# A Perceiver layer on one core: products and projections moved up in the head, one exponential behind the next pair's copies, and identity products redistributed in the routing

## Chip, cores and metric

One core of a Trainium2 chip runs the whole kernel. The metric is the device time of one execution in microseconds (us). All tensors are float32 unless said otherwise.

## What is computed

Three layers in a row on x (64 sequences of 32 tokens, width 128), each on the layer-normed x and added to it: a cross attention over a context of 257 rows per sequence (16 heads of 8), a self attention over the 32 tokens with 8 heads and a compressed key and value, and a mixture of 8 experts of which every token uses the 2 with the largest router value.

```python
x = x + xattn(ctx, ctx, _layernorm(x), Wv, Wk, Wq, Wo, bo)
x = x + attn(_layernorm(x), W_dkv, W_uk, W_uv, W_dq, W_uq, W_qr, W_kr, W_out, ...)
x = x + ffn(_layernorm(x), w_router, w_gate, w_up, w_down)
# xattn, per sequence and head
attn = softmax((query @ Wq.T) @ (keys @ Wk.T).T / 8 ** 0.5)
out = (attn @ (values @ Wv.T)) @ Wo.T + bo
# ffn: two largest of softmax(x @ w_router.T), their weights scaled to sum 1
out = sum_over_two_experts(weight * (silu(x @ gate.T) * (x @ up.T)) @ down.T)
```

## The kernel before

x is held as X, 16 tiles of 128 rows by 128 columns. Every engine has its own program, written out by hand in the order in which it is to run; semaphores tie the programs together. An engine runs its own program strictly in order. There is no scheduler.

**Head.** VectorE norms x into XL, tile by tile (L600). TensorE waits for the identity matrix I128, multiplies it five times with itself (`keep_busy(5, 5)`; such products write to a bank that nobody reads), projects the last context row of all sequences (L920), then, for each group n of four tiles: `turn_x(n)` transposes them (L913), ScalarE copies them to XLT (`normed_out`, L406), TensorE multiplies by Wq (`project_queries`, L917), and ScalarE scales the result back into XL (`scale_queries`, L409). All 16 tiles are through before the first sequence's context is projected to keys and values (`project`, L942 and L943), which ScalarE copies into KV (`keys_and_values`, L422). GpSimd subtracts the last context row from each context first (`shift_context`, L301), masks the queries by head (`mask_queries`, L290) and adds the bias bo to X (L338).

**Cross attention.** 64 steps, one per sequence: scores (L951), maxima on VectorE (L620), exponentials on ScalarE (L430), transposes (L958), weighted values (L971). The contexts are projected three steps ahead. Before step 0 TensorE also makes the absorbed weights of the second attention (`absorb`, L929 and L933), which VectorE copies to WA and Wvo; the second score product waits for that.

**Second attention.** Two tiles make a pair; there are 8 pairs in a software pipeline. For pair n: normed tiles xl (L464), transposed (L1016), projected (`queries_and_keys`, L1026), softplus on ScalarE and VectorE (L474, L479, L689), rotation on VectorE for pairs 0 and 1 and on GpSimd for the others (`rotated`, L361 to L368), then transposes of the rotated queries and keys (`turn_queries`, `turn_keys`, L1039, L1048), copied by ScalarE to XT (L489) and KB (L496), score products (L1061), VectorE's centring of the scores (L722 to L729), the exponential on ScalarE (`softmax_exp`, L502), VectorE's transpose of it (L734), weighted values (L1072) and the output projection (L1087). The second four queries' transposes go to the same bank as the first, so they wait for its copy. `queries_and_keys(n)` waits for the softplus of the pair before.

**Routing and experts.** After the third norm, TensorE transposes the rows (L1080) and multiplies by the router (L1130, `route`). VectorE picks the two largest per token in two batches (`two_largest`), ending in MK. Behind it stand, on TensorE, L1141 to L1145 (counts and places), `keep_busy(12, 0)`, and the listing product of 32 pieces (L1153), piece by piece behind VectorE's SA (L834). Its result gives the addresses of the gathers on GpSimd, whose first tiles start the experts (L1168, L1176).

## Time and profile before

| | us |
|---|---|
| three timed executions | 444.79, 445.99, 447.88; median 445.99 |
| profiled execution, whole | 444.27 |
| its span | 442.4 |
| TensorE busy (4106 products) | 395.7 |
| VectorE, ScalarE, GpSimd busy | 317.5, 312.5, 231.3 |

Times of rows are counted from the start of the span. Lines with an L are those of the kernel before. PE is TensorE, DVE VectorE, ACT ScalarE, POOL GpSimd, SP the engine that issues most transfers. A float32 product is two passes, so two instructions in the trace; a transpose is one.

### The profile page before, as it was taken

The numbers are of one execution on the slowest core, as the hardware profiler recorded it, in microseconds if no ns is written. First come the engines' busy times: TensorE is split into PE (matmuls) and PEld (weight loads), VectorE is DVE, ScalarE is ACT, GpSimd is POOL, SyncE is SP. The second block draws the span as 40 slices with busy tenths as digits, with TensorE's granted clock in tenths as the row PEclk, the third lists the DMA queues.
The fourth block names the chain that finished last, engine by engine and source line by source line (L and its number), as shares of the span: only waits on it lengthen the run. The fifth ranks groups of instructions, "written<-read, shape, count | busy, mean of one in ns | idle before, by whom it ended". The sixth has DMA issues, their size and how long they took to land. (4 is left out here: it accounts for less than half of the span.)

```text
span 442.4 us, 13987 instructions
## 1 busy us (share of the span) xinstructions
PE 395.7 (89%) x4106; PEld 317.0 (72%) x4106; DVE 317.5 (72%) x939; ACT 312.5 (71%) x892; POOL 231.3 (52%) x445
## 2 busy tenths in 40 slices
PE   2889999999999999999997859998887999999930
PEld 2467777777777777777765646677687999999930
DVE  5567887888888888878875675888975565555636
ACT  4478888898888898888886676743214777777524
POOL 0735656556556556566542156782004777775530
PEclk9999999999999999999999998999958999999995
DMA  6234333321333111111000000000200221111026
GB/s 179 75 85 136 102 89 90 100 85 45 96 89 92 45 36 46 37 36 47 25 3 1 0 1 0 3 1 1 96 1 25 56 55 50 54 50 45 30 74 242
DMA packets 21201, 25.67 MB, mean 58 GB/s; under 512 B 4464, under 2 KB 17712, under 8 KB 21040
## 3 DMA queue, kind: packets, MB, share of 16 engines
q1 hardware_dynamic: 18688, 21.04, 16.3%
q0 software_dynamic: 2048, 4.20, 3.2%
q8 instruction: 18, 0.29, 0.3%
q14 instruction: 15, 0.12, 0.1%
q10 hardware_dynamic: 432, 0.02, 0.1%
HBM read 21.05 MB, written 4.19 MB: 57 GB/s over the span
## 5 line engine op out<-in xcount | busy, mean ns | idle before, releaser
L430 ACT ACTIVATE PR<-PS,nmax 128x257 f32<-128x257 f32 x256 | 118.0, 474 | 25.6 <-DVE nmax L620 25.5
L620 DVE TENSOR_REDUCE nmax<-PS 128x1 f32<-128x257 f32 x256 | 91.0, 417 | 36.3 <-PE PS L951 36.3
L958 PE MATMUL PS<-I,PR 128*128 128x128 f32 x512 | 66.4, 273 | 0.0
L1168 PE MATMUL PS<-XGT,GU 128*128 (+1 forms) x468 | 59.8, 279 | 0.0
L958 PEld LDWEIGHTS PS<-I,PR 128*128 128x128 f32 x512 | 58.0, 141 | 0.3 <-issue 0.3
L1168 PEld LDWEIGHTS PS<-XGT,GU 128*128 128x128 f32 x468 | 56.6, 196 | 0.0
L306 POOL TENSOR_TENSOR O<-OM 128x64 f32<-128x64 f32 x64 | 20.4, 319 | 67.1 <-DVE OM L640 67.1
L378 POOL DMA_INDIRECT XG<-x_table,IDX x32 | 30.7, 959 | 44.6 <-DVE IDX L850 35.2
L430 ACT ACTIVATION_READ_ACCUMULATOR PR<-PS,nmax 128x1 f32 x256 | 52.0, 203 | 0.0
L951 PE MATMUL PS<-KV,QM 32*128 32x257 f32 x512 | 45.8, 427 | 1.9 <-ACT PR L430 1.2
L301 POOL TENSOR_TENSOR CR<-CR,CL 128x256 f32<-128x256 f32 x64 | 39.2, 614 | 10.1 <-DMA CR<-ctxT 10.1
L625 DVE COPY PT<-PS 128x512 f32<-128x512 f32 x64 | 43.4, 679 | 0.0
L971 PE MATMUL PS<-PT,KV 128*32 128x128 f32 x1024 | 41.3, 279 | 2.2 <-ACT PT L435 2.2
L382 POOL DMA_INDIRECT y_table<-YA,IDY x32 | 31.3, 978 | 19.0 <-DVE YA L883 13.8
L971 PEld LDWEIGHTS PS<-PT,KV 128*32 128x32 f32 x1024 | 24.1, 109 | 23.3 <-issue 23.0
L422 ACT ACTIVATE KV<-PS 128x512 f32<-128x512 f32 x64 | 39.2, 613 | 1.6 <-PE PS L943 1.6
L942 PE MATMUL PS<-WvS,CR 128*128 128x128 f32 x256 | 39.2, 276 | 0.9 <-ACT KV L422 0.8
L435 ACT ACTIVATE PT<-PS 128x512 f32<-128x512 f32 x64 | 38.9, 607 | 1.2 <-PE PS L958 1.2
L943 PE MATMUL PS<-CR,WkS 128*128 128x256 f32 x128 | 38.2, 380 | 0.0
L951 PEld LDWEIGHTS PS<-KV,QM 32*128 32x128 f32 x512 | 20.1, 182 | 23.7 <-ACT PR L430 18.6
L297 POOL TENSOR_TENSOR RI<-BM,rinv 128x128 f32<-128x128 f32 x64 | 25.5, 399 | 20.6 <-DVE rinv L630 19.8
L942 PEld LDWEIGHTS PS<-WvS,CR 128*128 128x128 f32 x256 | 33.7, 191 | 2.1 <-issue 2.1
(192 smaller groups left out, 755.4 us busy)
## 6 DMA issues: line engine op xcount, KB each, us to landing
CR<-ctxT SPq DMA_DIRECT2D x64, 128.0 KB, 2.1
WE<-w_experts SPq DMA_DIRECT2D x8, 576.0 KB, 3.8
Y<-y_table SPq DMA_DIRECT2D x4, 512.0 KB, 4.9
NAMES<-lanes SPq DMA_DIRECT2D x1, 1288.0 KB, 6.1
X<-x SPq DMA_DIRECT2D x4, 256.0 KB, 4.3
x_table<-xe SPq DMA_DIRECT2D x4, 256.0 KB, 2.8
out<-X SPq DMA_DIRECT2D x4, 256.0 KB, 2.3
XG<-x_table,IDX POOLq DMA_INDIRECT x32, 2.6
```

Of the source, the lines that this page charges most:

```text
L301: g.tensor_tensor(CR[:, j, :], CR[:, j, :], bc(CL[:, bass.ds(k, 1)], [128, 2 * KC]), ALU.subtract).then_inc(shifted, 1)
L422: a.activation(KV[:, j, :, 0:2 * KC], bank[6][:, :].rearrange("p (c n) -> p c n", c=2), ACT.Copy).then_inc(kv_copied, 1)
L430: a.activation(PR[:, j % 2, gr, 0:S], src, ACT.Exp, bias=bias, accum_out=rsum[:, j % 2, gr:gr + 1]).then_inc(exped, 1)
L435: a.activation(PT[:, 1, :], bank[5][:, :], ACT.Copy).then_inc(pt_act, 1)
L620: v.tensor_reduce(nmax[:, gr:gr + 1], bank[gr][:, 0:S], AX.X, ALU.max, negate=True).then_inc(max_ready, 1)
L625: v.tensor_copy(PT[:, 0, :], bank[4][:, :]).then_inc(pt_dve, 1)
L942: t.matmul(bank[6][:, D * ch + 2 * KC:D * ch + 2 * KC + D], CR[:, j % 4, KC * ch:KC * ch + KC], WvS[:, :], start=True, stop=True)
L943: t.matmul(bank[6][:, 0:2 * KC], WkS[:, :], CR[:, j % 4, :], start=True, stop=True).then_inc(kv_proj, 1)
L951: t.matmul(bank[gr][:, 0:S], QM[rows, j % 4, :, :].rearrange("p h q -> p (h q)"), KV[rows, j % 4, 0, :], start=True, stop=True).then_inc(s ...
L958: ins = t.transpose(bank[4 + ch][:, 128 * gr:128 * gr + 128], PR[:, j % 2, gr, KC * ch:KC * ch + KC], I128[:, :])
L971: ins = t.matmul(bank[7][32 * gr:32 * gr + 32, 384:512], KV[:, j, 1, KC * ch + 32 * gr:KC * ch + 32 * gr + 32], PT[:, ch, 128 * gr:128 * g ...
L1168: ins = t.matmul(bank[bk][:, 128 * n:128 * n + 128], GU[:, s % WRING, half + 128 * n:half + 128 * n + 128], XGT[:, bass.ds(tile_of(s, own) ...
```

## The change

Four edits, all in the written order of the engines' programs.

1. Head. GpSimd first zeroes OT (a tile that is not used until later), and TensorE multiplies OT by itself 16 times before it waits for the identity. Context 0 is projected between queries 0 and the transposes of group 2, context 1 between queries 2 and queries 3; ScalarE's copies stand accordingly. GpSimd does the shifts of contexts 1 to 3 only behind the whole first norm (`ln_out`), the mask of sequence 0 ahead of the shift of context 3.
2. Second attention. In the iteration n = 1 ScalarE does the exponential of pair 1 behind the copies of pair 2's turned queries and keys, not ahead of them.
3. Routing. 14 identity products in place of 5 stand between the last router product and L1141.
4. Routing. 8 identity products in place of 12 stand between L1145 and L1153.

```diff
--- before.py
+++ after.py
@@ -166,6 +166,7 @@
         rot_step, rot_act = sem("rot_step"), sem("rot_act")
         absorbed, absorbed_out = sem("absorbed"), sem("absorbed_out")
         wqr_in = sem("wqr_in")
+        warm_zeroed = sem("warm_zeroed")
         qm_ready, kv_proj, kv_copied = sem("qm_ready"), sem("kv_proj"), sem("kv_copied")
         scores, max_ready, exped, sums_inv = sem("scores"), sem("max_ready"), sem("exped"), sem("sums_inv")
         shifted, last_zeroed, o_shifted = sem("shifted"), sem("last_zeroed"), sem("o_shifted")
@@ -319,20 +320,24 @@
                     shift_context(k + 4, j, unit + 1)
                 if not isinstance(k, int) or k >= 1:
                     sum_heads(k - 1, (j - 1) % 4, unit - (j == 0))
+            g.memset(OT[:, :], 0.0).then_inc(warm_zeroed, 1)
             g.memset(KV[:, :, 0, S - 1:S], 0.0).then_inc(last_zeroed, 1)
             g.wait_ge(in_last, 16)
-            for j in range(4):
-                shift_context(j, j, 0)
+            shift_context(0, 0, 0)
             g.wait_ge(in_wqk, 96)
             g.wait_ge(in_rot, 48)
             for n in range(3):
                 g.tensor_tensor(CKB[:, n, :, 128:132], bc(BM[:, :].unsqueeze(1), [128, 2, 4]),
                                 bc(BM[:, :].unsqueeze(1), [128, 2, 4]), ALU.mult).then_inc(b["zeroed"], 1)
+            g.wait_ge(ln_out, T)
+            for j in range(1, 3):
+                shift_context(j, j, 0)
             g.wait_ge(q_scaled, 1)
             g.wait_ge(last_copied, 1)
-            for j in range(4):
+            mask_queries(0, 0)
+            shift_context(3, 3, 0)
+            for j in range(1, 4):
                 mask_queries(j, j)
-            g.wait_ge(ln_out, T)
             for n in range(4):
                 s = slice(4 * n, 4 * n + 4)
                 g.tensor_tensor(X[:, s, :], X[:, s, :], bc(boB[:, :].unsqueeze(1), [128, 4, D]), ALU.add).then_inc(x_biased, 1)
@@ -410,16 +415,21 @@
                              scale=XD ** -0.5).then_inc(q_scaled, 1)
             a.wait_ge(last_proj, 1)
             a.activation(VL[:, :], bank[6][:, 0:B], ACT.Copy).then_inc(last_copied, 1)
-            normed_out(0)
-            for n in range(1, 4):
-                normed_out(n)
-                scale_queries(n - 1)
-            scale_queries(3)
             def keys_and_values(k, j):
                 a.wait_ge(kv_proj, k + 1)
                 if counts(k - 3):
                     a.wait_ge(pv_done, k - 3)
                 a.activation(KV[:, j, :, 0:2 * KC], bank[6][:, :].rearrange("p (c n) -> p c n", c=2), ACT.Copy).then_inc(kv_copied, 1)
+            normed_out(0)
+            normed_out(1)
+            scale_queries(0)
+            keys_and_values(0, 0)
+            normed_out(2)
+            scale_queries(1)
+            normed_out(3)
+            scale_queries(2)
+            scale_queries(3)
+            keys_and_values(1, 1)
             def exps(k, j):
                 if counts(k - 1):
                     a.wait_ge(p_turned, 2 * k - 2)
@@ -439,8 +449,6 @@
                 turned_copy(k)
                 if not last or k + 3 < B:
                     keys_and_values(k + 3, (j + 3) % 4)
-            for k in range(2):
-                keys_and_values(k, k)
             exps(0, 0)
             keys_and_values(2, 2)
             for k in range(4):
@@ -509,14 +517,14 @@
             for n in range(-4, PAIRS):
                 if n == 0:
                     root_inverse(a, AT_2B, 2, EARLY, T)
-                if n == 1:
-                    softmax_exp(1)
                 if 0 <= n + 1 < PAIRS:
                     turned_queries(n + 1, 0)
                     if n == 0:
                         softmax_exp(0)
                     turned_keys(n + 1)
                     turned_queries(n + 1, 1)
+                if n == 1:
+                    softmax_exp(1)
                 if n + 4 == PAIRS - 1:
                     a.wait_ge(b["shift"], 2)
                 if 0 < n + 4 < PAIRS:
@@ -902,6 +910,9 @@
                 v.tensor_tensor(X[:, s, :], X[:, s, :], Y[:, s, 1, :], ALU.add).then_inc(c["out"], 1)
         @block.tensor
         def _(t):
+            t.wait_ge(warm_zeroed, 1)
+            for m in range(16):
+                t.matmul(bank[5][:, 0:128], OT[:, :], OT[:, :], start=True, stop=True)
             t.wait_ge(in_ident, 16)
             def keep_busy(n, bk):
                 for m in range(n):
@@ -919,10 +930,8 @@
             t.wait_ge(in_wqk, 96)
             t.matmul(bank[6][:, 0:B], WvS[:, :], CL[:, :], start=True, stop=True).then_inc(last_proj, 1)
             turn_x(0)
-            for n in range(1, 4):
-                turn_x(n)
-                project_queries(n - 1)
-            project_queries(3)
+            turn_x(1)
+            project_queries(0)
             def absorb():
                 t.wait_ge(in_attn, 16 * 4)
                 for h in range(NH):
@@ -988,8 +997,12 @@
                 turn(k, j, 1)
                 if not last or k + 3 < B:
                     project(k + 3, j + 3, unit)
-            for k in range(2):
-                project(k, k, 0)
+            project(0, 0, 0)
+            for n in range(2, 4):
+                turn_x(n)
+                project_queries(n - 1)
+            project(1, 1, 0)
+            project_queries(3)
             t.wait_ge(q_scaled, 4)
             t.wait_ge(last_zeroed, 1)
             score(0, 0)
@@ -1134,7 +1147,7 @@
                 route(n)
             turn_rows_of(3)
             route(3)
-            keep_busy(5, 0)
+            keep_busy(14, 0)
             flat = lambda ap: ap.rearrange("p t e -> p (t e)")
             t.wait_ge(in_moe, 16 * 3)
             t.wait_ge(c["chosen"], 2)
@@ -1143,7 +1156,7 @@
             t.wait_ge(c["tot_out"], 1)
             t.matmul(bank[5][:, 0:128], TOT[:, :], parts["places_before"], start=False, stop=True)
             t.matmul(bank[6][:, 0:E - 1], TOT[:, :], parts["starts"], start=True, stop=True).then_inc(c["placed"], 1)
-            keep_busy(12, 0)
+            keep_busy(8, 0)
             for q in range(N2):
                 if q in (0, 4, 8, 16, 24):
                     t.wait_ge(c["steps"], (0, 4, 8, 16, 24).index(q) + 1)
```

TensorE's program from its start. Before; the names are the identity I, the context products (CR, WvS, WkS), transposes of XL, and projections of queries (XLT, WqS):

```order
L908 MATMUL PS<-I 128x128 x5
L920 MATMUL PS<-CL,WvS 128x64
L913 MATMUL PS<-I,XL 128x128 x8
L917 MATMUL PS<-XLT,WqS 128x512
L913 MATMUL PS<-I,XL 128x128 x4
L917 MATMUL PS<-XLT,WqS 128x512
L913 MATMUL PS<-I,XL 128x128 x4
L917 MATMUL PS<-XLT,WqS 128x512 x2
L942 MATMUL PS<-WvS,CR 128x128 x2
L943 MATMUL PS<-CR,WkS 128x256
L942 MATMUL PS<-WvS,CR 128x128 x2
L943 MATMUL PS<-CR,WkS 128x256
```

All projections of queries stand ahead of all context products. TensorE's program from its start in the changed kernel, with the same names and OT for the zeroed tile:

```order
L915 MATMUL PS<-OT 128x128 x16
L919 MATMUL PS<-I 128x128 x5
L931 MATMUL PS<-CL,WvS 128x64
L924 MATMUL PS<-I,XL 128x128 x8
L928 MATMUL PS<-XLT,WqS 128x512
L951 MATMUL PS<-WvS,CR 128x128 x2
L952 MATMUL PS<-CR,WkS 128x256
L924 MATMUL PS<-I,XL 128x128 x4
L928 MATMUL PS<-XLT,WqS 128x512
L924 MATMUL PS<-I,XL 128x128 x4
L928 MATMUL PS<-XLT,WqS 128x512
L951 MATMUL PS<-WvS,CR 128x128 x2
```

The 16 products on OT are new at the top, and the context products (L951 and L952 after, L942 and L943 before) of sequence 0 stand ahead of the transposes of groups 2 and 3, those of sequence 1 ahead of the last projection of queries.

GpSimd's program in the head, before (CR is the context shift, CKB small masks, QM the masked queries, X the bias):

```order
L322 MEMSET KV 128x4
L301 ISA
L301 TENSOR_TENSOR CR<-CR,CL 128x256 x4
L329 TENSOR_TENSOR CKB<-BM 128x2x4 x3
L290 TENSOR_TENSOR QM<-XL,HM 128x128 x4
L338 TENSOR_TENSOR X<-X,boB 128x512 x4
```

The four shifts stand in one piece. GpSimd's program in the head of the changed kernel:

```order
L323 MEMSET OT 128x128
L324 MEMSET KV 128x4
L302 ISA
L302 TENSOR_TENSOR CR<-CR,CL 128x256
L330 TENSOR_TENSOR CKB<-BM 128x2x4 x3
L302 TENSOR_TENSOR CR<-CR,CL 128x256 x2
L291 TENSOR_TENSOR QM<-XL,HM 128x128
L302 TENSOR_TENSOR CR<-CR,CL 128x256
L291 TENSOR_TENSOR QM<-XL,HM 128x128 x3
L343 TENSOR_TENSOR X<-X,boB 128x512 x4
```

Three of the four shifts moved behind CKB (and, by the new wait in the diff, behind the whole first norm), and one mask moved between them; the bias keeps its place at the end.

ScalarE's program in the iteration n = 1 of the second attention, before (SE is the exponential, XT and KB the copies of pair 2, xl the next norm, EX and LG its softplus):

```order
L502 ACTIVATE SE<-SD 128x512
L489 ACTIVATE XT<-PS 128x4x4x32
L496 ACTIVATE KB<-PS 64x256 x2
L489 ACTIVATE XT<-PS 128x4x4x32
L464 ACTIVATE xl<-X,shift,rstd 128x128 x2
L474 ACTIVATE EX<-PS 128x576
L479 ACTIVATE LG<-EX 128x576
```

The exponential stands ahead of all copies for pair 2. ScalarE's program in the same iteration of the changed kernel:

```order
L497 ACTIVATE XT<-PS 128x4x4x32
L504 ACTIVATE KB<-PS 64x256 x2
L497 ACTIVATE XT<-PS 128x4x4x32
L510 ACTIVATE SE<-SD 128x512
L472 ACTIVATE xl<-X,shift,rstd 128x128 x2
L482 ACTIVATE EX<-PS 128x576
L487 ACTIVATE LG<-EX 128x576
```

SE moved from ahead of the first XT to behind the second, and stands directly ahead of xl.

## Rows read from the trace of the kernel before

**Rows 1.** The page, part 2: granted clock of TensorE, tenths, 40 slices of 11 us
```profile
PEclk9999999999999999999999998999958999999995
```

**Rows 2.** Timeline: start us, us, engine, line, operation, operands, count [idle before, its releaser]
```profile
7.93 2.51 PE L908 MATMUL PS<-I 128*128 128x128 f32 x10 [7.93 <-DMA I<-ident]
...
10.08 5.43 DVE L600 TENSOR_SCALAR XL<-X,mean,rstd 128x128 f32<-128x128 f32 x16 [0.53 <-ACT rstd L236]
...
10.95 2.42 POOL L301 TENSOR_TENSOR CR<-CR,CL 128x256 f32<-128x256 f32 x4 [10.11 <-DMA CR<-ctxT]
...
13.78 1.92 PE L917 MATMUL PS<-XLT,WqS 128*128 128x512 f32 x2
...
17.54 2.03 PE L917 MATMUL PS<-XLT,WqS 128*128 128x512 f32 x4
...
17.86 4.93 POOL L338 TENSOR_TENSOR X<-X,boB 128x512 f32<-128x512 f32 x4
...
19.41 0.61 PE L942 MATMUL PS<-WvS,CR 128*128 128x128 f32 x4
...
22.27 0.72 PE L951 MATMUL PS<-KV,QM 32*128 32x257 f32 x8
...
24.17 1.11 PE L929 MATMUL PS<-ukT,uqT 64*64 64x32 f32 x16
...
26.45 0.72 PE L951 MATMUL PS<-KV,QM 32*128 32x257 f32 x8 [0.58 <-DVE Wvo L661]
...
242.03 3.29 PE L908 MATMUL PS<-I 128*128 128x128 f32 x28
...
313.01 2.10 DVE L744 TENSOR_SCALAR xe<-X,mean,rstd 128x128 f32<-128x128 f32 x8
```

**Rows 3.** Chain of waits through pairs 1 and 2: start us, us, what
```profile
264.17 0.59 ACT XT L489
...
265.49 3.71 PE PS L1026 x8
...
271.82 0.60 PE PS L1039 x4
...
273.75 2.06 PE PS L1026 x8
```

**Rows 4.** Timeline, around pairs 0 to 3 of the second attention
```profile
257.01 1.41 POOL L361 TENSOR_TENSOR MC<-SPL,cosT 128x576 f32<-128x576 f32 x1 [6.39 <-DVE SPL L689]
...
260.68 0.80 POOL L368 TENSOR_TENSOR TT<-MS,MC 128x288 f32<-128x288 f32 x1
...
261.54 0.65 PE L1039 MATMUL PS<-I,TT 128*128 128x128 f32 x4 [0.49 <-POOL TT L368]
...
263.52 0.75 DVE L689 SCALAR_TENSOR_TENSOR SPL<-LG,PS 128x576 f32<-128x576 f32 x1
...
264.81 0.67 DVE L734 STREAM_TRANSPOSE PTb<-SE 128x512 f32<-128x512 f32 x1
```

**Rows 5.** Windows there: stretch, its length, busy us (instructions) by engine, granted clock
```profile
262.40:264.80 2.40, 0.01 (x1) 0.00 (x0) 2.37 (x4) 1.16 (x3) 0.45 (x1) 1.00 0.00 0
...
265.30:268.70 3.40, 3.40 (x8) 1.76 (x7) 0.18 (x1) 1.46 (x4) 3.27 (x4) 0.50 0.00 0
```

**Rows 6.** Timeline of the routing
```profile
320.98 2.48 PE L908 MATMUL PS<-I 128*128 128x128 f32 x10
...
324.70 0.77 PE L1141 MATMUL PS<-RC,MK 128*128 128x128 f32 x2 [1.25 <-DVE MK L803]
...
329.62 1.35 DVE L834 TENSOR_TENSOR SA<-NAMES,inner_b 128x512 bf16<-128x512 bf16 x3
...
331.14 4.09 PE L1153 MATMUL PS<-SV,SA 128*128 128x64 bf16 x32
```

**Rows 7.** Windows from the routing to the first expert tile
```profile
326.70:330.10 3.40, 3.40 (x17) 3.40 (x17) 2.90 (x11) 0.72 (x1) 0.00 (x0) 0.50 0.00 0
...
337.90:341.00 3.10, 0.34 (x2) 0.14 (x2) 0.91 (x5) 1.56 (x3) 2.19 (x4) 0.90 0.15 42
```

## The prediction

> **What bounds the kernel now.** I read the page first: the strip of TensorE's (PE's) granted clock [rows 1] has 9 nearly everywhere, and an 8 or a 5 at four places from slice 25 on: places where PE had stood or done little. Then the timeline of the first 30 us, the chain of waits, and the timeline and the windows around the dips. Three places matter.
>
> *The head.* Until the first score product at 22.27 nothing of the long loop runs; from there the 64 steps repeat unchanged. So what the head loses, the end loses. The reader is to see in [rows 2] that the early PE work goes at half pace: ten passes of the identity take 2.51 us (0.25 each, against 0.112 in a later run of 24 or 28), and the two 512-column passes at 13.78 take 1.92 against 2.03 for four at 17.54. The clock column says 1.00 there, but it has no record before 16.13; the durations show 1.2 GHz before it and 2.4 after it. VectorE's 16 XL tiles take 5.43 us, 0.34 each, where eight of the same operation take 2.10 (0.26) at 313.01. GpSimd's four context shifts (10.95 to 13.4) lie on top of them. Behind that PE does all projections of x (to 19.4), then two of the context (19.41 to 22.3), one after another.
>
> *Pairs 0 and 1 of the second attention.* In the chain of waits [rows 3] ScalarE waits at 263.6 for VectorE's centred scores of pair 1 before it copies the turned queries of pair 2 (264.17), though PE had those in place at 262.19 [rows 4]. PE stands from 262.4 to 264.8, the clock then drops, and the eight passes at L1026 take 3.71 us instead of 2.06 [rows 3, 5].
>
> *Routing.* The five identity products after the last router product are over at 323.46, and L1141 then waits 1.25 for the chosen tokens (MK) until 324.70. All of this and the twelve identities behind it go at half clock [rows 6, 7]; the listing product L1153 starts at 331.14 when they end, though VectorE's first columns of SA are there at about 330.0.
>
> **The change, part by part.**
>
> *Head, warming.* Sixteen products on a zeroed OT come ahead of the wait for the identity. The memset has no row of its size; it lies between 0 and the 0.6 of a context shift, which has twice its columns and reads too, so PE starts at 0.8 to 1.4. Cold they take 16 x 0.50 = 8.0 us and end at 9.4 at worst; where the clock rises half way they end near 7.5. The identity lands at 7.93, and its five products take 1.1 to 2.5. The first XL is not there before 10.35, so the warming costs between 0 and 1.5 us (both parts cold to the end), and as the clock rose at 330.1 under a run of the same product, I take 0. What it buys is the clock.
>
> *Head, VectorE.* With only one shift (0.6 us) under them, the sixteen XL take 16 x 0.26 = 4.2 plus 0.4 for the overlapped ones: done at 14.7 instead of 15.5, tile 7 at 12.6. A page has the reason (the Trainium skill, GPSIMD Engine Reference, Key points: GpSimd shares its SBUF interfaces with VectorE, and contends with instructions in a 2-port mode); the trace agrees, 0.34 against 0.26.
>
> *Head, order of PE and ScalarE.* At full clock, by [rows 2]: a projection of queries 0.9 to 1.0, a projection of a context 1.04 (19.41 to 20.45), four transposes 0.45 from start to next. From tile 7: turned 12.85; queries 0 to 13.8; context 0 to 14.8; turn 2 to 15.2; queries 1 to 16.1; turn 3 to 16.5; queries 2 to 17.4; context 1 (needs the copy of context 0, over at 15.4, and shift 1, about 15.5) to 18.4; queries 3 to 19.3. ScalarE's copies of 0.6 fit between (its last one of queries ends at 19.9, and that of context 1 at 20.4). The first score product stands at 19.95 instead of 22.27. Behind it: context 2 waits for the copy at 20.4, ends 21.5; the absorbed weights, VectorE's copy of Wvo and the second score follow as before, where that score stood 2.3 after the weights' start (24.17, 26.45): now 23.9. Gain 2.5. GpSimd is the next in line: shifts 1 and 2 to 16.0, four masks (some 0.4 each) and shift 3 to 18.1, the bias of X (4.93) to 23.1. VectorE needs it before its step 0, at 23.2 or later, so it hides, with 0.1 to 0.8 us to spare. Each further microsecond there would count.
>
> *Pairs.* The same instructions in another order (an XT copy or the exponential 0.6, the keys' two 0.75). ScalarE copies XT at 262.2 to 262.8, the keys to 263.6, and PE's second transposes run 262.85 to 263.5, the second XT at 263.6 to 264.2; then the exponential, 264.2 to 264.85, 0.6 later than before. VectorE took it up at 264.81 anyway (L734), so the delay costs 0.05. L1026 now waits for VectorE's SPL (263.52 + 0.75 = 264.3) instead of 265.3: gain 0.95. Next late is GpSimd's rotation of pair 3: its four operations took 257.01 to 261.48, 4.5 us [rows 4], so they end at 268.8; PE comes to them 2.1 (L1026) and the 2.6 that lay between 269.2 and 271.82 after 264.35, at 269.05, so that hides by 0.2. If the clock stays up, the 3.71 also becomes 2.1: a further 1.55, all in all 2.5. The rows of one execution show the dip; the runs behind the median need not all have had it. I take 0.95 + half of 1.55 = 1.7, ends 0.9 and 2.5.
>
> *Routing.* Nine more identities ahead of L1141, four fewer behind it. Where they stand, from 320.98, ten passes took 2.48: the clock is at half. Fourteen would take 14 x 0.496 = 6.9 us and end at 327.9, 3.3 after the tokens are chosen. If the clock rises under them, as it did at 330.1 under the twelve that stand behind L1145, say at 324 to 326.7, the rest take 0.22 each and they end between 325.7 and 327.3: a delay of 1.1 to 2.6. In return L1141 to L1145 (2.2 us) go in 1.4, and the eight behind in 1.8, so that L1153 waits for VectorE alone, whose first columns would have been ready at 330.0, 1.1 ahead of 331.14. Sum: delay 1.1 to 2.6, less 0.8, less 1.1: between -0.8 and +0.7; with the clock never rising 3.3 - 1.1 = +2.2. I take +0.5, since the row's own dip (it began in the stretch up to 320.9) sits near the bad end.
>
> *Sum.* 444.27 - 2.5 - 1.7 + 0.5 = 440.6 for an execution like the profiled one (span 442.4 and 1.9 around it). That one is 1.7 below the median 445.99; against the median it is **442.3**.
>
> **A rule against it.** Between 10.3 and 12.85 the new PE order has, besides one 64-column product, only eight transposes. In this trace the clock dropped at 265.3, after six transposes and 2.4 us without work, and again before 341, after 0.34 us of them in 3.1 [rows 5, 7]. The same can happen at 12 to 14 us in the head. Then queries 0 and context 0, and half of what follows, cost double for about 3.4 us, as at 265.3 to 268.7, which takes back 1.6: the first score at 21.6, gain 0.9 instead of 2.5. The Trainium skill has a rule for it (TensorE: Matmul & The Clock Gate, Part 4, PE-mode transpose: work in transpose mode does not count as PE-busy in the same way, and the full clock does not engage for it); by this rule the time would be 443.9, the first rival below.
>
> **Rivals.**
> 1. *The warmth is lost again in the head*, or a product of zeros does not bring it. For it: the two dips named. Against: here PE is never without work for more than some 0.3 us at a time, and queries 0, a full product of 512 columns, comes at 12.85. Head 0.9: 445.99 - 0.9 - 1.7 + 0.5 = 443.9.
> 2. *The pair's edit gives only its order*, 0.95, as its dip is rare or stays: 443.1.
> 3. *The identities hold up the routing* (the other side). Fourteen cold products end at 327.9, L1141 waits 3.3, and 2.2 arrive at the end. This decides the sign from the point where head and pairs together give less than 2.2; with 0.9 and 0.9 the time is 446.4. For it: the clock is low just there. Against: the clock rose at 330.1 under a run of twelve of the same product, before they were over [rows 6, 7].
> 4. *Better than the sum*: both dips gone for all executions and the routing 0.8 shorter: 445.99 - 2.5 - 2.5 - 0.8 = 440.2.
>
> **How the numbers follow.** Chances: the forecast 0.40, rival 1 0.22, rival 2 0.12, rival 3 0.08, rival 4 0.18. The range reaches from 439.6 (the fourth, 0.6 beyond it for the spread of the median) to 445.2, which leaves out half of the third and the far ends of the others, together 2 in 10. One per cent, about what a measurement of this kernel can tell from no change, is 4.5 us: below 441.5 lie all of rival 4, nearly half of the forecast's own spread (plus or minus 1.5) and a little of rival 2: 0.38. Above 450.5 would need more than rival 3: 0.04. The rest, 0.58, is within 1%.
>
> **What the next profile would show.** Head: identity passes at 0.112 by 8 us; XL over at 14.7; first score product at 20.0 (21.6 by rival 1, with queries 0 taking 1.9 for two passes). Second score at 23.9, waiting for Wvo, not for the bias. Pairs: second XT ahead of SE in ScalarE's order, L1026 of pair 4 about 1 us after the centred scores and in 2.1 us. Routing: end of the fourteen against the end of MK; L1153's start set by VectorE. The forecast is wrong in its first term if the score stands later than 20.5, in its second if the rotation on GpSimd or the clock holds PE, in its third if L1141 starts over 2.6 us after MK.

## The result and the profile after

| | before | changed |
|---|---|---|
| median, first comparison (4 runs each) | 445.39 us (443.58 to 447.88) | 439.4 us (438.76 to 440.6) |
| ratio, 95% interval | | 0.9864 (0.9832 to 0.9895) |
| median, measured again (20 and 9 runs) | 444.45 us | 441.2 us (438.65 to 443.54) |
| ratio, 95% interval | | 0.9896 (0.9859 to 0.9933) |
| profiled execution, and its span | 444.27 us, 442.4 us | 439.47 us, 437.6 us |

The changed kernel is faster by 1.4% in the first comparison and by 1.0% in the second; all its 13 runs together have a median of 440.5 us. Forecast were 442.3 us and a range from 439.6: the first comparison lies 2.9 us below the one and just below the other. Medians and ratios leave out one slow execution of the kernel before, of 1298 us.

The same six boundaries in both profiles give one stretch per part of the change. A runs from the start to the second group of score products, B to the first group of latent score products of the second attention, C from there to the third such group (pairs 0 and 1), D to the end of the last MK, E to the end of IDX (the addresses of the gathers; this is the routing), F to the first expert down-product (L1176 before), G to the end.

| us | A head | B | C pairs | D | E routing | F | G | span |
|---|---|---|---|---|---|---|---|---|
| before | 26.45 | 226.88 | 17.82 | 53.41 | 11.43 | 9.39 | 97.02 | 442.4 |
| changed | 24.77 | 226.90 | 15.28 | 53.41 | 11.88 | 8.30 | 97.06 | 437.6 |
| difference | -1.68 | 0 | -2.54 | 0 | +0.45 | -1.09 | 0 | -4.8 |
| forecast | -2.5 | 0 | -1.7 | 0 | +0.5 | 0 | 0 | -3.7 |

The strip of the granted clock on the page of the changed kernel:

```profile
PEclk9899999999999999999999999999886999999985
```

Against [rows 1] the 8 of slice 25 is gone (pairs). Around the routing there stand 8, 8 and 6 in slices 29 to 31, where there were 5 and 8 in slices 30 and 31. A new 8 stands in slice 2: the head.

The head, from the timeline of the changed kernel (L915 is the new run of products on zeros, L924 the transposes of x, L928 the queries' projection, L960 the score):

```profile
1.00 5.25 PE L915 MATMUL PS<-OT 128*128 128x128 f32 x32 [1.00 <-POOL OT L323]
...
8.32 1.38 PE L919 MATMUL PS<-I 128*128 128x128 f32 x10 [2.06 <-DMA I<-ident]
...
10.49 4.63 DVE L608 TENSOR_SCALAR XL<-X,mean,rstd 128x128 f32<-128x128 f32 x16 [0.53 <-ACT rstd L237]
...
11.08 0.66 PE L931 MATMUL PS<-CL,WvS 128*128 128x64 f32 x2 [1.38 <-DMA boB<-bo]
...
11.53 2.06 PE L924 MATMUL PS<-I,XL 128*128 128x128 f32 x8
...
13.39 1.48 PE L928 MATMUL PS<-XLT,WqS 128*128 128x512 f32 x2
...
16.02 1.02 PE L928 MATMUL PS<-XLT,WqS 128*128 128x512 f32 x2
...
20.76 0.72 PE L960 MATMUL PS<-KV,QM 32*128 32x257 f32 x8 [0.69 <-ACT XL L414]
...
24.77 0.72 PE L960 MATMUL PS<-KV,QM 32*128 32x257 f32 x8 [0.58 <-DVE Wvo L669]
```

And the windows of the head (columns as in [rows 5]):

```profile
8.30:9.70 1.40, 1.38 (x10) 1.19 (x10) 1.33 (x10) 0.00 (x0) 0.00 (x0) 1.00 0.28 54
9.70:11.30 1.60, 0.22 (x1) 0.25 (x2) 1.04 (x6) 0.43 (x2) 0.00 (x0) 0.85 0.82 248
11.30:14.70 3.40, 3.40 (x12) 2.33 (x13) 3.40 (x13) 1.42 (x3) 1.35 (x4) 0.57 0.83 208
```

The products on zeros brought the clock: it is full from 4.0 us on, and ten identity passes take 1.38 us where they took 2.51 [rows 2]. Then PE stands still from 9.70 to 11.08, when the input of L931 has landed. The clock falls at 10.8, while PE stands, and stays at half for 3.4 us. So the transposes and part of the first projection of queries go at half clock, and the projection takes 1.48 us instead of 1.0. That is rival 1's outcome, but not by the way it described: the first transpose came at 11.53, behind the fall. The first score stands at 20.76 against 22.27.

Pairs 0 to 3 in the changed kernel's timeline (L497 copies XT, L504 the keys, L510 is the moved exponential, L697 makes SPL, L1039 is the first product of the next pair, L373 ends GpSimd's rotation):

```profile
260.56 0.60 ACT L497 ACTIVATE XT<-PS 128x512 f32<-128x512 f32 x1 [0.40 <-PE PS L1052]
261.05 0.75 ACT L504 ACTIVATE KB<-PS 64x256 f32<-64x256 f32 x2
...
261.86 0.75 DVE L697 SCALAR_TENSOR_TENSOR SPL<-LG,PS 128x576 f32<-128x576 f32 x1
261.90 0.60 ACT L497 ACTIVATE XT<-PS 128x512 f32<-128x512 f32 x1
262.40 0.62 ACT L510 ACTIVATE SE<-SD 128x512 f32<-128x512 f32 x1
...
262.71 2.29 PE L1039 MATMUL PS<-WQK,xlT 128*128 128x512 f32 x8 [0.84 <-issue]
...
263.15 0.67 DVE L742 STREAM_TRANSPOSE PTb<-SE 128x512 f32<-128x512 f32 x1
...
266.35 0.81 POOL L373 TENSOR_TENSOR TT<-MS,MC 128x288 f32<-128x288 f32 x1
...
267.54 0.66 PE L1052 MATMUL PS<-I,TT 128*128 128x128 f32 x4
```

The same product in the timeline of before:

```profile
265.30 3.91 PE L1026 MATMUL PS<-WQK,xlT 128*128 128x512 f32 x8
```

(The 265.49 and 3.71 of [rows 3] are its piece of the chain of waits, which begins where the product ahead of it ends.) Both XT copies now stand ahead of the exponential. L1039 starts 0.1 us after SPL is there, where it started 1.0 us after it (264.27 to 265.30), and takes 2.29 us instead of 3.91. GpSimd's rotation is over at 267.16 and PE comes to it at 267.54: hidden by 0.4 us, forecast 0.2.

Routing, timeline of the changed kernel (L1154 is the old L1141, L1166 the old L1153):

```profile
317.07 5.45 PE L919 MATMUL PS<-I 128*128 128x128 f32 x28
...
320.17 0.19 DVE L811 TENSOR_TENSOR MK<-OH 128x32 f32<-128x32 f32 x1
322.36 0.39 PE L1154 MATMUL PS<-RC,MK 128*128 128x128 f32 x2
...
323.64 2.03 PE L919 MATMUL PS<-I 128*128 128x128 f32 x16
...
326.96 2.18 PE L1166 MATMUL PS<-SV,SA 128*128 128x64 bf16 x16 [1.29 <-DVE SA L842]
```

The fourteen identities hold L1154 back by 2.0 us (MK is there at 320.36), within the forecast's 1.1 to 2.6. In return the products from L1154 to the start of L1166 run at full clock (the second half clock of the routing begins at 328.3, inside L1166), and L1166 waits for VectorE alone: from L1154 to L1166 it is 4.60 us, where it was 6.44 (324.70 to 331.14, [rows 6]). What is won behind is paid ahead.

### The profile page after: what moved, and what is told of

Read it like the earlier page. It is cut to its first block and busy times, and to the rows that moved or that the text cites. A ratio compares the mean times of both kernels' runs of the same rounds, so it can differ in the third digit from the quotient of the medians.

```text
span 437.6 us, 14073 instructions
## 1 busy us (share of the span) xinstructions
PE 397.4 (91%) x4148; PEld 320.7 (73%) x4148; DVE 317.8 (73%) x939; ACT 312.6 (71%) x892; POOL 231.7 (53%) x446
## 5 line engine op out<-in xcount | busy, mean ns | idle before, releaser
L440 ACT ACTIVATE PR<-PS,nmax 128x257 f32<-128x257 f32 x256 | 118.2, 475 | 25.5 <-DVE nmax L628 25.4
L1181 PE MATMUL PS<-XGT,GU 128*128 (+1 forms) x468 | 58.7, 275 | 0.0
L1181 PEld LDWEIGHTS PS<-XGT,GU 128*128 128x128 f32 x468 | 55.4, 192 | 0.2 <-issue 0.2
L960 PE MATMUL PS<-KV,QM 32*128 32x257 f32 x512 | 45.8, 427 | 2.6 <-ACT PR L440 1.2
L302 POOL TENSOR_TENSOR CR<-CR,CL 128x256 f32<-128x256 f32 x64 | 39.2, 614 | 12.9 <-DMA CR<-ctxT 10.9
L951 PE MATMUL PS<-WvS,CR 128*128 128x128 f32 x256 | 39.1, 275 | 0.0
L960 PEld LDWEIGHTS PS<-KV,QM 32*128 32x128 f32 x512 | 20.1, 182 | 24.9 <-ACT PR L440 18.6
L952 PE MATMUL PS<-CR,WkS 128*128 128x256 f32 x128 | 38.2, 380 | 0.0
L560 ACT ACTIVATE GU<-WE 128x768 f32 x39 | 32.6, 840 | 3.5 <-issue 3.5
```

Of the source, the lines that this page charges most:

```text
L302: g.tensor_tensor(CR[:, j, :], CR[:, j, :], bc(CL[:, bass.ds(k, 1)], [128, 2 * KC]), ALU.subtract).then_inc(shifted, 1)
L440: a.activation(PR[:, j % 2, gr, 0:S], src, ACT.Exp, bias=bias, accum_out=rsum[:, j % 2, gr:gr + 1]).then_inc(exped, 1)
L951: t.matmul(bank[6][:, D * ch + 2 * KC:D * ch + 2 * KC + D], CR[:, j % 4, KC * ch:KC * ch + KC], WvS[:, :], start=True, stop=True)
L952: t.matmul(bank[6][:, 0:2 * KC], WkS[:, :], CR[:, j % 4, :], start=True, stop=True).then_inc(kv_proj, 1)
L960: t.matmul(bank[gr][:, 0:S], QM[rows, j % 4, :, :].rearrange("p h q -> p (h q)"), KV[rows, j % 4, 0, :], start=True, stop=True).then_inc(s ...
L1181: ins = t.matmul(bank[bk][:, 128 * n:128 * n + 128], GU[:, s % WRING, half + 128 * n:half + 128 * n + 128], XGT[:, bass.ds(tile_of(s, own) ...
```

## The experiments

Each was timed beside the kernel before, whose median was 444.54 us beside the first three and no_warm, 444.45 beside no_routing, hold_head, warm_only and after_again, and 445.1 beside the other four. "Before +" edits are made on the kernel before, "changed," on the changed one. The executions of one kernel scatter by several us, so the stretches of the profiles carry most of what follows; each run has one profile.

| run | edit | median (runs) | ratio (95%) |
|---|---|---|---|
| head_only | before + all edits of the head | 443.14 (12) | 0.9954 (0.993 to 0.9977) |
| pair_only | before + exponential moved | 439.81 (6) | 0.9891 (0.9856 to 0.9926) |
| routing_only | before + 14 and 8 identities | 445.43 (12) | 0.9997 (0.9973 to 1.0022) |
| no_warm | changed, no products on zeros | 440.82 (6) | 0.9907 (0.9874 to 0.9939) |
| no_routing | changed, with 5 and 12 | 440.54 (6) | 0.9887 (0.9843 to 0.993) |
| hold_head | changed, more identities in the head | 439.09 (6) | 0.9866 (0.9828 to 0.9904) |
| warm_only | before + products on zeros | 444.91 (12) | 1.0011 (0.9981 to 1.004) |
| fill_gap | before + 8 products in the pairs' gap | 441.24 (6) | 0.9897 (0.9865 to 0.9929) |
| route7 | changed, 7 instead of 14 | **438.15 (6)** | 0.9849 (0.9816 to 0.9882) |
| shifts_only | before + three context shifts later | 444.05 (12) | 0.9983 (0.996 to 1.0007) |
| hold_all | hold_head, route7 and fillers in pairs 0 and 1 | 438.98 (6) | 0.9854 (0.9822 to 0.9886) |

### One part at a time

**head_only.** The head's edits as in the diff above, with the old pairs and the old routing.

> Before with the head's edits alone. Theory A (each edit is worth what its own stretch gave in the profile after: head 1.7, pairs 2.5, routing -0.45, experts' dip 1.1): second score product at 24.8 instead of 26.45, time 1.7 us below before, and the later dips of the clock fall where they happen to. Theory B (most of the 6 us is the clock, set going by the warm head): 3 us or more below before, although pairs and routing are untouched. Rival C (the head is a wash): 0 to 0.8 us.

Measured: head 25.40 instead of 26.45, median 0.5% lower, an interval that leaves 1 out and stands for 1.0 to 3.1 us. In this profile the clock fell at 12.7 us (10.8 in the changed kernel) and again at 26.3, which made stretch B 0.9 longer.

**pair_only.**

```diff
-                if n == 1:
-                    softmax_exp(1)
                 if 0 <= n + 1 < PAIRS:
...
                     turned_queries(n + 1, 1)
+                if n == 1:
+                    softmax_exp(1)
```

> Before with the exponential of pair 1 moved alone. Theory A: the gap between the second transposes of pair 2 and L1026 of pair 4 closes by 1.1 us, and where the clock dipped there, it no longer does: 1.1 to 2.5 us below before, 1.8 over several runs. Rival: the rotation on GpSimd takes it back, 0.3 us or less.

Measured: 1.1% faster by itself. That is 4.7 us of the medians where 1.1 to 2.5 were expected, and as much as the whole change gives: by the medians (439.81 against 440.5) head and routing add nothing to it that can be told. Stretch C is 15.28 us, as in the changed kernel. The timeline of pair_only:

```profile
263.72 0.60 ACT L489 ACTIVATE XT<-PS 128x512 f32<-128x512 f32 x1
264.21 0.62 ACT L502 ACTIVATE SE<-SD 128x512 f32<-128x512 f32 x1
...
264.51 2.29 PE L1026 MATMUL PS<-WQK,xlT 128*128 128x512 f32 x8 [0.83 <-issue]
```

The new order alone turns the 3.91 us of L1026 into 2.29. C accounts for 2.54 of the 4.7 us; more on the rest stands under "The pairs".

**routing_only.**

```diff
-            keep_busy(5, 0)
+            keep_busy(14, 0)
...
-            keep_busy(12, 0)
+            keep_busy(8, 0)
```

> Before with 14 and 8 identity products instead of 5 and 12, alone. Theory A (as in the profile after): L1141 starts 1.8 to 2.6 us after MK, L1153 is no longer held by identities, in sum 0.45 us slower than before in one run, between 0.8 faster and 0.7 slower over several. Rival D (the identities pay by ending the half clock ahead of L1153 and keeping it off the first expert tile): 1 to 2 us below before.

Measured: no difference in time. The timeline shows the same delay as the changed kernel, 2.2 us from MK's end to L1141:

```profile
321.19 5.71 PE L908 MATMUL PS<-I 128*128 128x128 f32 x28
...
324.37 0.19 DVE L803 TENSOR_TENSOR MK<-OH 128x32 f32<-128x32 f32 x1
326.74 0.39 PE L1141 MATMUL PS<-RC,MK 128*128 128x128 f32 x2
```

**no_routing** (the changed kernel with 5 and 12 again).

> The changed kernel with 5 and 12 identity products as before. Theory A: MK is followed by L1141 at once, the product behind it goes at half clock as in the kernel before, and 0.4 us or so is gained: 0 to 0.8 us below the changed kernel. Rival D (the fourteen pay by the clock): 0.5 us or more above it.

Measured: 440.54 us against 441.2 for the changed kernel beside it, not to be told apart. Stretch E is the sharper view. In the seven profiles with 5 and 12 it was 10.82 to 11.43 us, mean 11.08; in the five with 14 and 8 it was 11.88 to 12.18, mean 12.02. So the edit costs 0.9 us in this stretch, whatever the head and the pairs do. The stretch behind it takes part of that back: two of the seven with 5 and 12 (before and shifts_only) had the clock at half from about 340 on, on the first expert tile, with F at 9.39 and 10.96, and none of the five with 14 and 8 had, with F at 8.20 to 8.30. E and F together have a mean of 19.9 us with 5 and 12 and of 20.3 with 14 and 8. Whether the identities keep that later dip away, two cases cannot tell.

### The head: what warms it, and does it last

**no_warm** (the changed kernel; the memset of OT, its wait and the sixteen products are left out).

> The changed kernel without the 16 products on zeros. Theory A: the head's gain comes from order and VectorE, and since the clock fell again at 11.3 us in the profile after, the warming is worth little: second score product 0.3 us or less later, 0 to 0.5 us slower than the changed kernel. Theory B: the warming carries the head, 1.5 us or more slower than the changed kernel.

Measured: 440.82 us, and a head of 23.86, shorter than the changed kernel's 24.77. The clock rose at 12.2 us by itself in this execution, just ahead of the projections (12.87), and did not fall again in the head. Before, it had risen at 16.1.

**warm_only** (before, with the memset and the sixteen products and nothing else).

> Before with the 16 products on zeros alone. If the warmth is worth something by itself: queries 0 at full clock, second score product at 25.3 or earlier instead of 26.45, 0.5 to 1 us below before. If the stretch of transposes takes it back: second score product at 26.0 or later, 0.3 us or less.

Measured: a ratio of 1.0011. The timeline of warm_only shows why:

```profile
1.00 6.51 PE L909 MATMUL PS<-OT 128*128 128x128 f32 x32 [1.00 <-POOL OT L323]
...
13.61 0.47 PE L918 MATMUL PS<-I,XL 128*128 128x128 f32 x1 [0.24 <-DVE XL L602]
13.87 1.91 PE L922 MATMUL PS<-XLT,WqS 128*128 128x512 f32 x2
...
26.87 0.72 PE L956 MATMUL PS<-KV,QM 32*128 32x257 f32 x8 [0.57 <-DVE Wvo L663]
```

The clock was full from 6.6 us and fell at 13.5, after PE had waited for one XL tile after another; queries 0 take 1.91 us for two passes, where they took 1.92 in [rows 2], and the head ends at 26.87, 0.4 later than before.

**hold_head.** The changed kernel, with five more identity products behind the identity's landing and one ahead of each of the first eight transposes, so that PE does not stand before 12.9 us:

```diff
-            keep_busy(5, 5)
+            keep_busy(10, 5)
             def turn_x(n):
                 for m in range(4):
+                    if n < 2:
+                        keep_busy(1, 5)
```

> The changed kernel with 10 identity products instead of 5 ahead of L920 and one ahead of each of the first eight transposes of x, so that TensorE is never with transposes alone there. Theory (the clock fell at 11.3 and 12.6 us in the profiles because of that stretch, and cost the head 0.8 us): the clock stays up from about 5 to 300 us, second score product at 24.0 or earlier, 0.6 us below the changed kernel. Rival: the extra products delay the transposes by as much, 0 us.

Measured: a window of hold_head, and the same stretch of the changed kernel profiled a second time (after_again), which had no fall either:

```profile
9.70:12.90 3.20, 3.20 (x31) 3.20 (x31) 2.67 (x11) 1.25 (x4) 1.32 (x4) 1.00 0.92 236
```

```profile
9.70:12.90 3.20, 2.35 (x11) 1.47 (x12) 2.76 (x10) 1.20 (x4) 1.26 (x4) 1.00 0.86 236
```

**after_again** is the changed kernel once more.

> The changed kernel itself, to stand beside the others on one chip. Theory A (head 1.4 to 1.7, pairs 2.5 nearly always, routing -0.4): about 4 us below before, with the places where the clock dips differing from the first profile.

Its timeline in the head:

```profile
12.86 1.02 PE L928 MATMUL PS<-XLT,WqS 128*128 128x512 f32 x2
...
19.78 0.72 PE L960 MATMUL PS<-KV,QM 32*128 32x257 f32 x8 [0.69 <-ACT XL L414]
...
23.79 0.72 PE L960 MATMUL PS<-KV,QM 32*128 32x257 f32 x8 [0.58 <-DVE Wvo L669]
```

This is the forecast's head nearly to the tenth: queries 0 at 12.86 (12.85), first score at 19.78 (19.95), second at 23.79 (23.9). The same code in the first profile lost the clock and ended at 24.77. So the rival and the forecast both happen, in different executions. hold_head kept the clock, but its own products delay the turned tiles: 24.24. Its runs lie closer together (standard deviation 0.6 us, against 1.9 for after_again) and their median is 2.1 lower; but the two ratios' intervals overlap, so that it gains time is not shown.

**shifts_only** (before, with GpSimd's context shifts 1 to 3 behind VectorE's XL).

> Before, with only GpSimd's shifts of contexts 1 to 3 moved behind the first norm. XL's sixteen tiles in 4.6 us instead of 5.4; TensorE's program is the old one and its clock half until 12 to 16 us: second score product 0.3 to 0.7 us earlier where the clock rises at the same time, time 0.5 us below before. Rival: TensorE's order is the bound, 0 us.

Measured: 0.9983, by its interval no difference in time. The head tells more. Lines of shifts_only, then the second score of routing_only (whose head is the old one) and of no_warm:

```profile
10.11 4.49 DVE L602 TENSOR_SCALAR XL<-X,mean,rstd 128x128 f32<-128x128 f32 x16 [0.53 <-ACT rstd L236]
...
24.28 0.72 PE L953 MATMUL PS<-KV,QM 32*128 32x257 f32 x8 [0.58 <-DVE Wvo L663]
```

```profile
25.32 0.72 PE L951 MATMUL PS<-KV,QM 32*128 32x257 f32 x8 [0.58 <-DVE Wvo L661]
```

```profile
23.86 0.72 PE L955 MATMUL PS<-KV,QM 32*128 32x257 f32 x8 [0.58 <-DVE Wvo L667]
```

With the three shifts out of the way the sixteen XL take 4.49 us (4.63 in the changed kernel) where they took 5.43. The Trainium skill (GPSIMD Engine Reference, Key points) says that GpSimd shares its SBUF interfaces with VectorE; the trace agrees, with these numbers. Set beside each other by the time at which the clock rose, the profiles also split the head's gain:

| head | clock full from | second score |
|---|---|---|
| old (before, pair_only, fill_gap) | 16.1 to 16.6 | 26.45 to 26.75 |
| old (routing_only) | 12.1 | 25.32 |
| old + shifts later (shifts_only) | 12.6 | 24.28 |
| + new order of PE and ScalarE (no_warm) | 12.2 | 23.86 |
| + products on zeros, clock held (after_again) | 6.6 | 23.79 |

So 1.1 to 1.4 us are the clock's, and came by themselves where it rose at 12.1; the shifts are worth 1.0, the order 0.4, the products on zeros 0.1 more. No profile has the new order with a rise at 16, so what the products on zeros secure there is not shown. Each step rests on one execution, and the inputs of the last four land up to 0.1 apart. That the median of shifts_only shows none of its 1.0 fits its profile, in which the clock also fell at 255.0 and 340.3.

### The pairs: order or clock

**fill_gap.** The order of before, with eight small products put into the gap where PE stood, so that only the clock differs:

```diff
+                for m in range({2: 8}.get(n, 0)):
+                    t.matmul(bank[6][:, 392:512], I128[:, :], I128[:, 0:120], start=True, stop=True)
                 for s in range(2):
```

> Before, with eight identity products (1.8 us at full clock) put where TensorE stands before the second transposes of pair 2; ScalarE's order is the old one. If the half clock at 265 comes of that idle stretch and is worth 1.5 us by itself: no dip there, pairs 0 to 2 (first to third group of score products) in 16.3 us instead of 17.8, time 1.5 us below before. If the dip belongs to ScalarE's order in another way: it stays, 0 us.

Measured: 1.0% faster than before, from products that compute nothing. That is 3.9 us of the medians where 1.5 were expected. Timeline and windows of fill_gap:

```profile
262.32 1.94 PE L1047 MATMUL PS<-I 128*128 128x120 f32 x16
...
265.60 2.22 PE L1026 MATMUL PS<-WQK,xlT 128*128 128x512 f32 x8
```

```profile
262.70:265.30 2.60, 1.97 (x18) 1.71 (x18) 2.57 (x5) 1.36 (x3) 0.66 (x1) 1.00 0.00 0
265.30:268.70 3.40, 3.40 (x22) 2.55 (x22) 0.48 (x1) 2.31 (x6) 3.27 (x4) 1.00 0.00 0
```

L1026 stands where it stood (265.60 with a head 0.30 longer, before 265.30) but takes 2.22 us instead of 3.91, and the clock stays at 1.00 where it was 0.50 in the same stretch [rows 5]. Stretch C is 16.14: of the 2.54 us, 1.68 (17.82 - 16.14) are the clock's and 0.86 (16.14 - 15.28) the order's.

**The dip was no accident of one execution.** Five profiles have the old order and no fillers. Stretch C is 17.82 us in before, head_only, routing_only and warm_only and 19.50 in shifts_only, each with 3.4 us at half clock from about 265 (shifts_only with 3.4 more from 255.0). In the new order C is 15.28 to 15.29 in six profiles and 16.9 to 17.0 in two (no_routing and no_warm), where the clock fell at 254.0 and 254.6. That dip came with either order, then, and the one at 265 only with the old. The window of no_routing that holds it:

```profile
254.40:257.80 3.40, 3.40 (x9) 1.77 (x8) 0.51 (x1) 1.76 (x5) 3.27 (x3) 0.56 0.02 5
```

A second finding came with it. Stretch D is 53.4 us in before and 54.5 in the four others of those five, which have a further 3.4 us at half clock from about 313. In the nine profiles with the new order or the filled gap it is 53.40 to 53.44. Why the later dip goes with the earlier one is open; no run tried it. C and D together give 2.5 to 3.7 us of pair_only's 4.7. The rest is not traced to a stretch, but it goes with the clock: the mean granted clock of pair_only's six executions is 0.971, of fill_gap's 0.969, and of before's beside them 0.961 and 0.960.

### The routing: how many identities

**route7.** The changed kernel with seven identities ahead of L1154, and eight behind L1158 as it has:

```diff
-            keep_busy(14, 0)
+            keep_busy(7, 0)
```

> The changed kernel with 7 identity products instead of 14 ahead of L1154, 8 behind as there. By the profiles the fourteen hold L1154 for 1.9 us and give 1.5 back; seven cold ones end with MK: L1154 at once, the clock half until later. From third score products to first expert product: 72.7 to 73.5 us instead of 73.6, 0 to 0.8 us below the changed kernel. Rival D: 0.5 us above it.

Measured: 438.15 us, the lowest median of all. The timeline:

```profile
316.72 3.33 PE L919 MATMUL PS<-I 128*128 128x128 f32 x14
...
319.81 0.19 DVE L811 TENSOR_TENSOR MK<-OH 128x32 f32<-128x32 f32 x1
...
320.15 0.77 PE L1154 MATMUL PS<-RC,MK 128*128 128x128 f32 x2
...
325.13 2.17 PE L1166 MATMUL PS<-SV,SA 128*128 128x64 bf16 x16 [1.29 <-DVE SA L842]
```

Seven end at 320.05, with MK at 320.00, and L1154 follows at once. MK to L1166 is 5.13 us instead of 6.60, and E 10.43 instead of 11.9. So the last seven of the fourteen cost 1.5 us and bring nothing back. Against the kernels with 5 and 12 (mean 11.08) route7 gains 0.65. The clock was back at 321.3 in route7 and at 325.6 in no_routing, where the twelve held L1166 at half clock. Whether eight were needed for that is not shown: twelve at full clock take 2.86 us (335.05 in before) and, from 321.81 on, would end at 324.7 by this estimate, still ahead of SA at 325.13. No run has seven and twelve, or five and eight. The median of route7 lies below the others, but the intervals overlap.

**hold_all** (the changed kernel with hold_head's products, route7's seven, and six products of fill_gap's kind at pairs 0 and 1).

> The changed kernel with the identity products of the head run (10 ahead of L920, one ahead of each of the first eight transposes), seven instead of fourteen in the routing, and six each ahead of the keys' transposes of pairs 0 and 1, where a dip at 254 us cost two profiles 1.6. If the dips are the reason for the changed kernel's spread: 438.6 us, runs within 1.5 us of each other, below both kernels. Rival: the extra products stand in the way of real ones, equal to the run with the head held.

Measured: 438.98 us. E is again 10.44 and C 15.29, but the clock fell at 25.4, behind the part of the head that was filled, and B grew by 0.9. More filling did not beat route7.

## Why the prediction was wrong, point by point

The forecast was 442.3, the median 439.4: 2.9 too high. Of that, 1.7 come from the step from the profile to the median, 1.1 from stretch F, which had no term, and 0.8 from the pairs; the head was 0.8 too good and takes as much back. Routing and rounding make up the rest.

- **From the profile to the median: the largest step that failed.** The sum gave 440.6 for an execution like the profiled one; it was 439.47. Then 1.7 was added, the distance from before's profile to its median. That distance was no fixed offset. Later medians of before are 444.5 to 445.1, within 0.9 of its profile's 444.27; for the changed kernel the distance was 0.1 the other way in the first comparison (439.47, median 439.4) and 2.5 in the second (438.70, median 441.2). It goes with the clock: the nine executions of after_again order themselves by it, from 438.65 to 438.85 us at a mean granted clock of 0.968 to 0.969, over 441.2 to 441.64 at 0.961, to 443.33 and 443.54 at 0.958. Part of before's distance is likely the dip at 313 (+1.1), which four of the five profiles in the old order have and the one shown lacked; the changed kernel's two profiles lack it too (D is 53.4 in both). Without the added 1.7 the forecast would have been 440.6. That this is close to the pooled median of 440.5 is in part luck, as the errors of head and pairs cancel.
- **Pairs, forecast -1.7, measured -2.54: the second step that failed.** "0.95 + half of 1.55": the order's 0.95 was 0.86 and the clock's 1.55 was 1.68, both well sized. Halving the second was the error. It rested on "the rows of one execution show the dip; the runs behind the median need not all have had it". Every profile with the old order had it, and none with the new. A dip behind a gap that the order itself makes, 2.4 us without work, should have been counted in full.
- **No term for stretch F: -1.09, the third.** Before had 3.4 us at half clock on its first expert tile [rows 7]; of the other profiles only shifts_only has it (10.96). The prediction names that dip and gives it no price. A chance dip of the one execution shown was carried as the kernel's own time.
- **Head, forecast -2.5, profile -1.68.** The order and every duration at full clock held; after_again gives -2.66, of which 1.1 are the clock's earlier rise, 1.0 the shifts and 0.4 the order (under shifts_only). What the first profile lost, 1.0, is a fall of the clock at 10.8 instead of 12 to 14 us, and inputs that landed about 0.4 later. The price of the fall was put at 1.6. The way of the fall was another than rival 1's in this profile, as PE stood without work from 9.70 and no transpose had run. In warm_only and head_only it was as described: the clock fell at 13.5 and 12.7, among the transposes. The Trainium skill (TensorE: Matmul & The Clock Gate, Part 4, PE-mode transpose) says that transposes do not count as PE-busy in the same way and that the full clock does not engage for them. These two falls agree with it. In after_again and no_routing, with the same transposes, the clock held, and in no_warm and shifts_only it rose at 12.2 and 12.6 in the midst of them, which does not agree; the measurements decide. "Warming costs 0" was right, but nothing was gained by it either: warm_only and no_warm show no loss without it.
- **Routing, forecast +0.5, profile +0.45.** The size holds against the one profile of before. The mechanism was as described (L1154 2.0 us late, then full clock up to L1166). The mean of E over all profiles with either pair of numbers gives +0.94, a little beyond the +0.7 given as the upper end with a rising clock; before's own E was the longest of its seven.
- **The rivals.** Rival 2 (order only) is refuted by pair_only and fill_gap. Rival 3 (the identities decide the sign) did not come: they ended 2.0 us after MK, not 3.3. Rival 4 had the pairs at their full 2.5, as measured, and gave 440.2, but with a routing 0.8 shorter, which became longer: its number is close for a reason that is partly wrong.

## What to carry to other kernels

When a waiting operation on a copying engine delays PE by about 1 us, look at the clock behind the gap too: here the gap's second price, 1.68 us, was twice the first. Size a run of filler products so that it ends when the real operand arrives (seven here); those beyond it delayed the chain by 1.5 us. And compare several profiles before a dip is called chance or rule: count the stretch in each, and see which edits go with it.

## What was not expected of the hardware

- The same program had its clock fall in other places from one execution to the next: in the changed kernel at 10.8, 314.6 and 328.3 us in one profile, at 313.8 and 327.5 in the next. The thirteen runs of that one kernel spread over 438.65 to 443.54 us.
- Products on zeros bring the full clock: in the profiles with them it was full from 3.9 to 7.0 us on, well before the first real operand, and from 12.1 to 16.6 us on in those without. In four of these eight (the changed kernel's first, head_only, warm_only, route7) it was lost again between 10.7 and 13.5 us, before the projections of queries.
- In all fourteen profiles the clock fell around the router's products, which are 8 columns wide, between 313.8 and 320.7 us, although PE was hardly idle: it was busy for 2.3 to 3.0 us of the 3.0 before that fall, with 15 to 24 of these passes and four transposes.
